# First attention: the exponentials of a pair's last two key chunks as one activation

## The diff under test

The last two exponentials of a pair become one activation of 128 x 1024 that reads both PSUM banks and writes both chunks. It takes the waits of both, and raises the count of finished exponentials by two at its end.

```diff
@@ exps(n, c)
                     act.wait_ge(pv_done, 6 * (n - 1) + c + 1)
-                    if c < 5:
-                        act.wait_ge(pool_added, 4 * (n - 1) + max(c, 1))
-                    else:
-                        act.wait_ge(dve_added, n)
+                    act.wait_ge(pool_added, 4 * (n - 1) + max(c, 1))
                 src = PS[:, E_BANK:E_BANK + 2, c % 2 * S:(c % 2 + 1) * S]
-                if c < CTB:
-                    tile_c = n // HP * CTB + c
-                    s_.activation(pT[c][:, :, :], src, ACT.Exp, bias=mask_bias[:, tile_c:tile_c + 1]) \
-                        .then_inc(exp_done, 1)
-                else:
-                    s_.activation(pT[c][:, :, :], src, ACT.Exp).then_inc(exp_done, 1)
+                tile_c = n // HP * CTB + c
+                s_.activation(pT[c][:, :, :], src, ACT.Exp, bias=mask_bias[:, tile_c:tile_c + 1]) \
+                    .then_inc(exp_done, 1)
+
+            def exps_latents(n):
+
+                act.wait_ge(st_done, 3 * n + 3)
+                if n > 0:
+                    act.wait_ge(pv_done, 6 * n)
+                    act.wait_ge(pool_added, 4 * n)
+                    act.wait_ge(dve_added, n)
+                s_.activation(pT_all[:, CTB:KT, :, :],
+                              PS[:, E_BANK:E_BANK + 2, :].rearrange("p h (c q) -> p c h q", c=2), ACT.Exp) \
+                    .then_inc(exp_done, 2)
@@ the loop over the pairs
-                exps(n, 4)
-                exps(n, 5)
+                exps_latents(n)
```

## What the kernel has to compute

```python
def _L0_xattn_ref(x, latents, mask, ...):
    xn = layernorm(x, ln_x_g, ln_x_b)
    ln = layernorm(latents, ln_l_g, ln_l_b)
    q = (ln @ Wq).reshape(b, m, h, d).transpose(0, 2, 1, 3)
    kv = jnp.concatenate([xn @ Wkv, ln @ Wkv], axis=1)
    ...
    qn = rmsnorm(q, qn_g) * scale
    kn = rmsnorm(k, kn_g)
    sim = jnp.einsum('bhid,bhjd->bhij', qn, kn)
    sim = jnp.where(padded_mask[:, None, None, :], sim, max_neg)
    attn = jax.nn.softmax(sim.astype(jnp.float32), axis=-1).astype(sim.dtype)
    out = jnp.einsum('bhij,bhjd->bhid', attn, v)
    ...
    return out @ Wout + bout
...
x = x + _L0_xattn_ref(ctx_1024, _layernorm(x, axis=-1), mask_BxS2_bf1, ...)
```

## Baseline

| what | value |
|---|---|
| time, median of 3 runs (lowest, highest) | 810.14 us (809.8, 812.68) |
| the profiled execution: its time, its span | 809.56 us, 807.8 us |
| TensorE matmuls (PE) busy | 689.9 us (85%) |
| VectorE (DVE) busy | 461.1 us (57%) |
| GpSimd (POOL) busy | 406.4 us (50%) |
| ScalarE (ACT) busy | 343.6 us (43%) |
| mean granted TensorE clock | 0.914 |

### One profiled run, no edit

How to read it: one execution, slowest core, us unless ns; L and a number is a source line. 1 busy time by engine, 2 the same in 40 slices (tenths; PEclk the granted TensorE clock), 3 DMA queues, 4 the chain that set the end, 5 groups by cost and what they waited for, 6 DMA issues and landing times.

```text
span 807.8 us, 13559 instructions
## 1 busy us (share of the span) xinstructions
PE 689.9 (85%) x4935; PEld 495.5 (61%) x4935; DVE 461.1 (57%) x854; ACT 343.6 (43%) x699; POOL 406.4 (50%) x389
## 2 busy tenths in 40 slices
PE   1759999999999999999999962959995266799997
PEld 1636767667676676766766651649995155455554
DVE  4747777677777777777677367003332354544444
ACT  1345666657666566666656221203331111322221
POOL 6447677676776767767776373760002781000000
PEclk9669999999999999999999995759998578899999
DMA  8430000000000000000000050125753110001110
GB/s 267 130 104 2 1 1 1 2 1 1 2 1 2 1 1 2 1 2 1 1 2 2 1 150 13 39 81 162 222 149 81 46 43 4 1 20 34 35 29 26
DMA packets 55768, 33.61 MB, mean 42 GB/s; under 512 B 13826, under 2 KB 54265, under 8 KB 55579
## 3 DMA queue, kind: packets, MB, share of 16 engines
q1 hardware_dynamic: 51722, 28.53, 12.5%
q0 software_dynamic: 2048, 3.28, 1.5%
q10 hardware_dynamic: 1936, 0.99, 0.5%
HBM read 25.83 MB, written 7.86 MB: 42 GB/s over the span
## 4 chain that ended last, share of the span: by engine, by line
PE 73%; POOL 9%; DVE 8%; issue 5%; DMA 3%; ACT 1%; SPq 0%; POOLq 0%; ACTq 0%; DVEq 0%
PE PS L697 11%; PE PS L684 10%; PE PS L619 7%; PE PS L632 7%; PE PS L642 5%; PE PS L653 4%; PE PS L981 4%; PE PS L878 4%; PE PS L678 4%; PE PS L968 3%; PE PS L971 3%; POOL oT L549 3%; POOL slots_in L539 3%; PE PS L888 3%; PE PS L706 2%
## 5 line engine op out<-in xcount | busy, mean ns | idle before, releaser
L1367 DVE TENSOR_REDUCE part_max<-PS 128x2 f32<-128x768 f32 x128 | 122.5, 957 | 67.7 <-PE PS L653 67.7
L475 POOL TENSOR_TENSOR p_sum<-p_sum,pT_all 128x512 f32<-128x512 f32 x96 | 122.1, 1272 | 44.1 <-ACT pT_all L1136 40.5
L1136 ACT ACTIVATE pT_all<-PS,mask_bias 128x512 f32<-128x512 f32 x128 | 85.2, 691 | 58.8 <-PE PS L684 58.8
L463 POOL TENSOR_TENSOR rk<-ssm,neg_half 128x8 f32<-128x8 f32 x64 | 106.6, 1665 | 5.3
L684 PE MATMUL PS<-qT,kT 64*128 64x256 f32 x768 | 100.0, 380 | 0.0
L697 PE MATMUL PS<-pT_all,v_cur 128*64 128x256 f32 x768 | 93.5, 383 | 0.0
L684 PEld LDWEIGHTS PS<-qT,kT 64*128 64x128 f32 x768 | 74.8, 191 | 9.7
L549 POOL DMA_INDIRECT oT<-slots_out,dest_out x32 | 33.1, 1034 | 87.6 <-DMA slots_out<-actT 78.5
L619 PE MATMUL PS<-w_qkv,actT 128*128 128x128 f32 x512 | 69.4, 281 | 1.8 <-DVE actT L1340 1.8
L1359 DVE TENSOR_TENSOR kn<-PS,rk 128x512 f32<-128x512 f32 x64 | 44.0, 687 | 41.8 <-POOL rk L463 41.8
L619 PEld LDWEIGHTS PS<-w_qkv,actT 128*128 128x128 f32 x512 | 64.2, 197 | 2.0 <-issue 2.0
(11 more groups left out here) (232 smaller groups left out, 1207.9 us busy)
## 6 DMA issues: line engine op xcount, KB each, us to landing
slots_in<-zero_row SPq DMA_DIRECT2D x1, 2560.0 KB, 10.8
w_qkv<-slots_in SPq DMA_DIRECT2D x32, 80.0 KB, 2.3
slots_out<-actT SPq DMA_DIRECT2D x32, 80.0 KB, 2.2
w_g<-in_L_ffn_wg SPq DMA_DIRECT2D x16, 128.0 KB, 2.4
w_u<-in_L_ffn_wu SPq DMA_DIRECT2D x16, 128.0 KB, 2.5
oT<-in_L_ffn_wg SPq DMA_DIRECT2D x16, 128.0 KB, 2.5
oT<-in_L_ffn_wu SPq DMA_DIRECT2D x16, 128.0 KB, 2.4
ctxT<-in_L_ffn_wd SPq DMA_DIRECT2D x16, 128.0 KB, 2.9
```

The lines of the kernel that those rows point to most:

```text
L463: g.tensor_tensor(rk[:, part], ssm[:, part], neg_half[:, 0:8], ALU.pow).then_inc(rk_done, 1)
L475: g.tensor_tensor(p_sum[n % 2][:, :, :], first[:, :, :], pT[c][:, :, :], ALU.add) \
L1136: s_.activation(pT[c][:, :, :], src, ACT.Exp, bias=mask_bias[:, tile_c:tile_c + 1]) \
L1367: v_.tensor_reduce(part_max[:, i // 2, i % 2, :], PS[:, M_BANK:M_BANK + 2, 0:NKEY // 2], AX.X, ALU.max) \
```

## Forecast, written ahead of the run

TensorE's matmuls were taken to bound the first attention; ScalarE's saving was off the path and GpSimd's later addition was offset by an earlier clamp, so nothing changed: 810.5 us, range 808.3 to 822.

## On the chip

New time over old: 1.0037, so close to no change.

| | before | after |
|---|---|---|
| time, median of 9 runs each | 810.81 us | 813.09 us |
| lowest, highest | 808.78, 812.68 | 812.43, 815.88 |
| profiled execution: its time, its span | 809.56, 807.8 us | 815.11, 813.4 us |
| first scores matmul to first output projection (starts in the trace) | 52.3 to 456.2: 403.9 us | 52.2 to 458.3: 406.1 us |

The ratio of after to before is 1.0037 (95% interval 1.002 to 1.0054): slower by 0.37%. It compares the means (813.73 and 810.72 us); the medians differ by 0.28%. The first attention of the profiled executions grew by 2.2 us, close to the difference of the medians (2.3 us); the means differ by 3.0 us, and no trace shows where the other 0.8 us lie.

The account below looks back on a forecast made before the run.

Parts of the forecast that it names:

- slower as the risk: Whole kernel: chance 0.36 of slower by over 0.5%, against 0.57 within 0.5% and 0.07 faster by over 0.5%.
- the sum: First attention: nothing saved or lost on TensorE, which gives the forecast of 810.5 us.
- ScalarE's saving: Last two exponentials of a pair, 1.09 us: one activation saves 0.1 us or less, off the path.
- GpSimd's addition of chunk 4 moves by 0.42 us: It must wait for both exponentials: starts near 318.13 instead of 317.71, ends near 319.40 instead of 318.98.
- The clamp of the square sums: GpSimd, next pair's sums, after chunk 4's addition: if ahead of VectorE's addition, ends near 319.69, earlier than 319.87.
- gains nothing: TensorE, already without gaps, gets no time from the clamp's earlier end: 810.5 us.
- is paid in full: TensorE's load at 322.53, after 0.39 us idle, comes just in time, so any delay there counts whole.
- The forecast of the slow side: VectorE's addition blocks the clamp until about 320.29, 0.4 us later; TensorE waits in 30 of 32 pairs: 821.5 us.

## Afterwards

### Why the prediction held, and which step of it failed

The forecast was no change within 0.5%, 810.5 us, with slower as the risk. Measured were 813.09 us against 810.81 (medians), a loss of 0.37% by the means (interval 0.2 to 0.54%): inside the forecast but for the edge of the interval, and a real loss where the sum had none. Its main cause is that the first half of the merged activation is counted as finished 0.47 us late, which makes GpSimd's power, whose result TensorE's next loads need, run into VectorE's addition and end late.

**TensorE sets the time, and ScalarE's saving is worth nothing: right.** Before, one 0.07 us gap per pair was all that TensorE's chain had. The one activation of 128 x 1024 takes 1.02 us where the two took 1.09, starts about 0.05 us later behind its scores and ends within 0.02 us of the same point of the pair, and nothing on TensorE came earlier.

**GpSimd's addition of chunk 4 moves by 0.42 us: right.** It moved by 0.47 us (from 0.73 to 1.20 us behind the pair's last scores), because the count of finished exponentials rises only at the end of the wide activation. With this late count put alone into the old kernel, its two activations and waits untouched, the time was 814.04 us (ratio 1.004); with two activations put back into the new kernel, under its four waits, it was 811.48 us (ratio 1.0004). So the late count is the cause of the loss, and neither the width of the activation nor its set of waits has a part that these runs can show.

**The clamp of the square sums gets in ahead of VectorE's addition of chunk 5: right.** Both are released by the end of GpSimd's addition. The forecast gave GpSimd 0.05 us to go on and VectorE 0.11; measured were 0.09 and 0.11, so the clamp won by 0.02 us, narrowly but in every pair: it took 0.24 us instead of 0.61, and none of the 64 clamps took over 0.251.

**The clamp ends earlier, and TensorE "gains nothing": here the prediction failed.** It followed the collision for one instruction and stopped, and so put the loss at nothing. Before, the clamp ran into VectorE's addition and paid 0.37 us; after, the power, the next instruction on GpSimd, does: it begins 0.30 us into the addition, takes 1.93 us instead of 1.67, and ends 0.16 us later than before. With half of VectorE's addition left out of the new kernel the power took 1.67 us again and TensorE's load of the scaled keys came as early as in the old one, although chunk 4 was added just as late; that kernel's median, 812.07 us, still lay 1.1 us over that of before, of which its trace explains 0.3 us. The Trainium skill, SBUF — State Buffer, section "Who interferes with whom", says that a VectorE instruction with two SBUF inputs contends with a GpSimd instruction that reads SBUF. The trace agrees: the addition of two SBUF tensors stretches the power by 0.26 us, while the scaling (one input in PSUM), which overlaps the power in both kernels, leaves it at 1.67 us in the kernel before.

**The load of the scaled keys comes just in time, so that a delay there "is paid in full": too strict.** Before, the load began 0.18 us after the scaling that it needs had ended; after, 0.06 us. Some 0.12 us of slack lay between them, and of the 0.16 us only 0.05 reached TensorE. The profile puts the 0.39 us of idle time before the load down to the scaling, but TensorE was still at the four matmuls ahead: before, the last three groups of loads began 0.58 and 0.59 us apart (321.36, 321.94, 322.53); after, 0.58 and 0.64 (309.77, 310.35, 310.99). Past that slack the rule holds: with chunk 4 added another 0.55 us later the load came 0.54 us later and the kernel took 827.21 us. The forecast of the slow side, 821.5 us, had the path right; the delay that took it was 0.16 us and not 0.4, and its sum was short (30 pairs at 0.4 us are 12 us, not 11). There is luck in the outcome: 0.16 us paid in full in 30 pairs, with the 0.5 us of the next paragraph, would have been 5.3 us or 0.65%, outside the forecast of 0.5%. The slack that the prediction denied made up for the collision that it missed.

**The end of the last pair was not in the sum.** There nothing covers GpSimd: TensorE's last sums waited 1.04 us for VectorE's addition instead of 0.56, 0.5 us once.

The sum that the prediction should have had: 30 pairs x 0.05 us + 0.5 us = 2.0 us; the traces show 2.2 us over the attention, the medians 2.3 us, the means 3.0 us. The rest of the 2.2 us is one pair of the traced execution that took 13.02 us instead of 12.73: its wide activation started 0.39 us behind its scores instead of 0.10 (127.22 us; why is not shown), and the extra 0.29 us reached TensorE whole.

### What to carry to other kernels

Merging two instructions delays the news of the first one's result: before doing so, list who waits for the first half, on which engine, and what stands in order behind that wait. When a change resolves a collision between two engines, look at the next instruction of the one that got in first: the collision may only have moved on to it. The idle time that a profile shows before a load (0.39 us here) is no measure of slack; the time from the end of what it needs to its start, compared between two kernels, is (0.18 and 0.06 us).

### What the runs showed of the hardware

The collision isn't symmetric. VectorE's addition, started 0.02 us after GpSimd's clamp, took 0.71 us instead of 0.69, though the clamp went on for 0.22 us; the clamp, started 0.17 us after the same addition, took 0.61 us instead of 0.24, and the power, started 0.30 us after it, 1.93 instead of 1.67. If all the extra time is a wait at the start, which no row shows by itself, both waits ended some 0.55 us into the addition of 0.7 us (worked out: 308.27 + 0.26 is 0.56 us after 307.97; 319.26 + 0.37 is 0.54 us after 319.09). That fits the half addition of 0.45 us: the power that started 0.30 us into it was not stretched. The Trainium skill, SBUF — State Buffer, section "SBUF: two separate sides", has whichever of the two starts first hold the shared pair of ports for the whole instruction, and the other block fully. The trace agrees in the main where VectorE was first, though the wait worked out above ends 0.15 us before the addition does; where the clamp was first VectorE lost only 0.02 us, so the clamp held it off for far less than the 0.24 us that it lasts.

The activation over both banks, 1.02 us, cost 0.07 us less than two of half its width back to back (1.09 us), less than the 0.17 us by which two single ones of 0.595 us would exceed it: the other 0.10 us was already hidden behind the first activation.
